# Rotary embedding of q and k: one pass over both, or one pass for each half

**Profiler page.** One profiled execution on the slowest core, in us unless ns is written; L12 is line 12 of the kernel. 1 busy time (PEld: TensorE's weight loads), 2 busy tenths in 40 slices (PEclk: granted clock), 3 DMA queues, 4 the chain that ended last, 5 costly groups with the idle time before them and its releaser, 6 DMA issues.

```text
span 2939.0 us, 70309 instructions
## 1 busy us (share of the span) xinstructions
PE 2567.4 (87%) x27016; PEld 2046.1 (70%) x27016; DVE 1919.5 (65%) x3364; ACT 1701.0 (58%) x4821; POOL 1176.2 (40%) x732
## 2 busy tenths in 40 slices
PE   4888988888859998999989998999878898888985
PEld 3676767677647776777767776777657677777774
DVE  5777666666456665666656665666667776666663
ACT  3666666666635554555545554555456766676663
POOL 5878767676430000000010000000088876767671
PEclk7999999999979999999999999999979999999998
DMA  4111111111010000000000000000001111111111
GB/s 116 31 33 29 27 32 28 31 27 30 20 41 9 7 4 9 9 8 7 1 13 8 7 4 13 9 7 4 1 21 31 32 28 30 27 30 29 31 29 35
DMA packets 81798, 65.28 MB, mean 22 GB/s; under 512 B 38983, under 2 KB 64371, under 8 KB 81523
## 3 DMA queue, kind: packets, MB, share of 16 engines
q1 hardware_dynamic: 81523, 61.57, 8.6%
HBM read 10.17 MB, written 2.10 MB: 4 GB/s over the span
## 4 chain that ended last, share of the span: by engine, by line
PE 69%; ACT 12%; issue 8%; DVE 7%; DMA 1%; SPq 1%; POOL 0%; DVEq 0%; POOLq 0%; ACTq 0%
PE ps_z L895 8%; PE ps_qk L862 7%; ACT probs L487 6%; PE ps_z L339 5%; PE ps_z L289 4%; PE ps_v L881 4%; PE ps_s L316 4%; PE ps_qk L245 4%; PE ps_t L356 3%; PE ps_v L245 3%; PE ps_w L920 3%; PE ps_t L326 3%; PE ps_w L911 2%; PE ps_w L925 2%; DVE ca_nmax L1216 2%
## 5 line engine op out<-in xcount | busy, mean ns | idle before, releaser
L770 POOL TENSOR_TENSOR rn<-ss,minus_half 128x16 f32<-128x16 f32 x128 | 373.7, 2919 | 149.8 <-DVE ss L659 148.5
L487 ACT ACTIVATE probs<-ps_s,nmax 128x128 f32<-128x128 f32 x1024 | 359.9, 382 | 47.6 <-DVE nmax L670 46.8
L1055 ACT COPY ca_pt<-ps_t 128x128 f32<-128x128 f32 (+3 forms) x384 | 163.2, 425 | 332.1 <-PE ps_t L881 332.1
L764 POOL TENSOR_TENSOR t<-t 128x1024 f32<-128x1024 f32 x128 | 303.6, 2372 | 107.6 <-DVE t L647 107.5
L895 PE MATMUL ps_z<-ca_pt,va 128*64 128x128 f32 x4608 | 307.2, 278 | 0.9 <-DVE ca_z L1194 0.9
L862 PE MATMUL ps_qk<-qm 64*128 64x512 f32 (+2 forms) x1152 | 278.5, 367 | 5.8 <-ACT ca_p L1079 5.8
L862 PE MATMUL ps_s<-qm 64*128 64x512 f32 (+2 forms) x1152 | 278.3, 367 | 0.0
L895 PEld LDWEIGHTS ps_z<-ca_pt,va 128*64 128x64 f32 x4608 | 246.4, 137 | 43.9 <-issue 37.5
L1305 POOL TENSOR_SCALAR xn<-x,ca_mv,ca_rstd 128x128 f32<-128x128 f32 x32 | 24.9, 793 | 620.4 <-PE ps_qk L936 620.3
L602 POOL TENSOR_TENSOR ln_ve<-ln_mv,eps_t 128x4 f32<-128x4 f32 x16 | 3.2, 201 | 638.8 <-DVE ln_mv L595 638.7
L1079 ACT ACTIVATE ca_p<-ps_qk,ca_nmax 128x128 f32<-128x128 f32 (+7 forms) x256 | 189.9, 742 | 117.5 <-DVE ca_nmax L1216 114.9
(11 more groups left out here) (194 smaller groups left out, 6957.5 us busy)
## 6 DMA issues: line engine op xcount, KB each, us to landing
v_mix<-v_cur SPq DMA_DIRECT2D x248, 128.0 KB, 2.3
m_cur<-m_sb SPq DMA_DIRECT2D x32, 256.0 KB, 2.5
h<-y SPq DMA_DIRECT2D x32, 128.0 KB
h<-y SPq DMA_DIRECT2D x32, 127.0 KB
result<-x SPq DMA_DIRECT2D x4, 512.0 KB, 4.2
x<-in_x_in SPq DMA_DIRECT2D x4, 448.0 KB, 7.2
cos_t<-in_rot_cos SPq DMA_DIRECT2D x2, 512.0 KB, 5.7
sin_t<-in_rot_sin SPq DMA_DIRECT2D x2, 512.0 KB, 6.1
```

The source lines that it names most:

```text
L487: e = sc.activation(probs[:, h, :], ps_s[:, P * h:P * h + P], ACT.Exp, bias=nmax[:, v % 2, h:h + 1], accum_out=rsum[:, v % 2, h:h + 1])
L764: g.tensor_tensor(t1[:, s % 2, :, :, :], t1[:, s % 2, :, :, :], t2[:, :, :, :], ALU.add)\
L770: g.tensor_tensor(rn[:, :], ss[:, :], minus_half[:, :], ALU.pow).then_inc(S["powered"], 1)
```

**Starting point.**

| | before |
|---|---|
| time, median of 3 runs | 2938.36 us (2934.64 to 2943.01) |
| the profiled execution, its time / its span | 2940.89 us / 2939.0 us |
| mean granted clock of TensorE | 0.962 |
| busy: PE / DVE / ACT / POOL | 2567.4 (87%) / 1919.5 (65%) / 1701.0 (58%) / 1176.2 (40%) us |
| chain that ended last: PE / ACT / issue / DVE | 69% / 12% / 8% / 7% |

**Computes.**

```python
x = x + 0.5 * stack(layernorm(x))
x = x + causal_attention(layernorm(x))
x = x + 0.5 * stack(layernorm(x))

def layer(x, wqkv, qs, ksc, wo, lg, lb, w1, b1, w2, b2):   # the stack is two of these
    q, k, v = split(shift_token(x) @ wqkv, 3)              # 8 heads of 64
    q, k = l2norm(q) * qs, l2norm(k) * ksc
    q = q * cos * scale + rotate_half(q) * sin * scale     # rotary_xpos
    k = k * cos / scale + rotate_half(k) * sin / scale
    x = x + local_attention(q, k, v) @ wo                  # windows of 64, own and previous
    h = layernorm(shift_token(x)) * lg + lb
    a, g = split(h @ w1 + b1, 2)
    return x + (a * gelu(g)) @ w2 + b2
```

**Modification.** PE signals `qk_made` after each half (first q, then k). ACT squares each half in an operation of its own. DVE rotates each half with a cosine and two sine multiplications of half the size: q when its square is there, then comes the copy of the transposed queries `q_out` and the addition of the attention's output, then k. The waits of PE for free banks of `ps_qk` are counted by halves too. The semaphore `rot_cos`, for which nothing waited, is gone.

```diff
@@ -171,7 +171,7 @@
             ln_stats ln_aggr ln_veps ln_rstd ln_out
             wqkv_hi wqkv_ready w1_hi w1_ready b1_folded b1_ready
             zeroed row_zeroed turned_in h_hi h_ready
-            qk_made squared rot_cos rot_sin rotated summed clamped powered scaled
+            qk_made squared rot_sin rotated summed clamped powered scaled
             q_turned k_turned q_ready k_ready s_made max_ready exp_done inverted
             p_lo_turned p_hi_turned pt_lo pt_hi v_made v_ready z_made z_normed z_turned z_ready
             o_made y1_ready
@@ -254,10 +254,10 @@
                             pe.wait_ge(S["u_done"], HC * (N + i - 3) + 2)
                         if i % T == 0:
                             pe.wait_ge(S["wqkv_ready"], 3 * lay + 3)
-                    wait(pe, S["squared"], U + s)
-                    wait(pe, S["rot_sin"], U + s)
-                    project(ps_qk[:, 0:BANK], 0, k)
-                    project(ps_qk[:, BANK:2 * BANK], 1, k).then_inc(S["qk_made"], 1)
+                    for c_ in range(2):
+                        wait(pe, S["squared"], 2 * (U + s - 1) + c_ + 1)
+                        wait(pe, S["rot_sin"], 2 * (U + s - 1) + c_ + 1)
+                        project(ps_qk[:, BANK * c_:BANK * c_ + BANK], c_, k).then_inc(S["qk_made"], 1)
 
                 def project_v():
                     wait(pe, S["v_ready"], U + s)
@@ -369,8 +369,8 @@
                         if m % T == 0:
                             pe.wait_ge(S["w1_ready"], DEPTH)
                     if j == 1 and unit(s):
-                        pe.wait_ge(S["squared"], U + s + 1)
-                        pe.wait_ge(S["rot_sin"], U + s + 1)
+                        pe.wait_ge(S["squared"], 2 * (U + s + 1))
+                        pe.wait_ge(S["rot_sin"], 2 * (U + s + 1))
                     if j == 2 and unit(s - 2):
                         pe.wait_ge(S["exp_done"], U + s - 1)
                     for c_, dst in enumerate(wide_banks(j)):
@@ -462,10 +462,11 @@
             for s in range(-1, SLOTS):
                 i, k = divmod(s, B)
 
-                def square():
-                    act.wait_ge(S["qk_made"], U + s + 1)
+                def square(c_):
+                    act.wait_ge(S["qk_made"], 2 * (U + s) + c_ + 1)
                     wait(act, S["summed"], U + s)
-                    sc.activation(sq[:, :, :, :], ps_qk[:, :], ACT.Square).then_inc(S["squared"], 1)
+                    sc.activation(sq[:, c_, :, :], ps_qk[:, BANK * c_:BANK * c_ + BANK],
+                                  ACT.Square).then_inc(S["squared"], 1)
 
                 def k_out(v):
                     first = 2 * (v // B % 2)
@@ -515,7 +516,8 @@
                     place_tile(0)
                     continue
                 if unit(s):
-                    square()
+                    square(0)
+                    square(1)
                 if unit(s - 2):
                     k_out(s - 2)
                 if unit(s - 3):
@@ -632,26 +634,23 @@
                     v.tensor_copy(q_t[:, u % 2, :, :], ps_t[:, :].rearrange("p (j t) -> p j t", j=PAIRS))\
                      .then_inc(S["q_ready"], 1)
 
-                def rotate_cos():
-                    dve.wait_ge(S["squared"], U + s + 1)
+                def rotate(c_):
+                    half = DH // 2
+                    src = ps_qk[:, BANK * c_:BANK * c_ + BANK].rearrange("p (h d) -> p h d", h=HEADS)
+                    dve.wait_ge(S["squared"], 2 * (U + s) + c_ + 1)
                     wait(dve, S["k_turned"], U + s - 1)
-                    v.tensor_tensor(t1[:, s % 2, :, :, :], ps_qk[:, :].rearrange("p (c h d) -> p c h d", c=2, h=HEADS),
-                                    cos_t[:, i, :, :].unsqueeze(2).broadcast_to([P, 2, HEADS, DH]),
-                                    ALU.mult).then_inc(S["rot_cos"], 1)
-
-                def rotate_sin():
+                    v.tensor_tensor(t1[:, s % 2, c_, :, :], src,
+                                    cos_t[:, i, c_, :].unsqueeze(1).broadcast_to([P, HEADS, DH]), ALU.mult)
                     wait(dve, S["rotated"], U + s)
-                    half = DH // 2
-                    src = ps_qk[:, :].rearrange("p (c h d) -> p c h d", c=2, h=HEADS)
                     for lo, hi in ((0, half), (half, 0)):
                         rot = v.tensor_tensor(
-                            t2[:, :, :, lo:lo + half], src[:, :, :, hi:hi + half],
-                            sin_t[:, i, :, lo:lo + half].unsqueeze(2).broadcast_to([P, 2, HEADS, half]),
+                            t2[:, c_, :, lo:lo + half], src[:, :, hi:hi + half],
+                            sin_t[:, i, c_, lo:lo + half].unsqueeze(1).broadcast_to([P, HEADS, half]),
                             ALU.mult)
                     rot.then_inc(S["rot_sin"], 1)
 
                 def sum_squares():
-                    dve.wait_ge(S["squared"], U + s + 1)
+                    dve.wait_ge(S["squared"], 2 * (U + s + 1))
                     wait(dve, S["powered"], U + s)
                     v.tensor_reduce(ss[:, :], sq[:, :, :, :].rearrange("p c h d -> p (c h) d"),
                                     AX.X, ALU.add).then_inc(S["summed"], 1)
@@ -717,16 +716,16 @@
                     continue
                 if unit(s - 3):
                     invert(s - 3)
+                if unit(s):
+                    rotate(0)
                 if unit(s - 2):
                     q_out(s - 2)
-                if unit(s):
-                    rotate_cos()
                 if unit(s - 4):
                     add_attention(s - 4)
+                if unit(s):
+                    rotate(1)
                 if k == 0 and tile(i - 2):
                     hidden_stats(i - 2)
-                if unit(s):
-                    rotate_sin()
                 if unit(s - 2):
                     row_max(s - 2)
                 if unit(s - 3):
@@ -760,7 +759,7 @@
                 i, k = divmod(s, B)
 
                 def add_rotated():
-                    pool.wait_ge(S["rot_sin"], U + s + 1)
+                    pool.wait_ge(S["rot_sin"], 2 * (U + s + 1))
                     g.tensor_tensor(t1[:, s % 2, :, :, :], t1[:, s % 2, :, :, :], t2[:, :, :, :], ALU.add)\
                      .then_inc(S["rotated"], 1)
```

**Estimate beforehand.** TensorE was taken to set the pace in the stacks, waiting for ScalarE's exponentials in k = 2 and 3. Losses of 3.8 us a tile over 31 tiles, 118 us, less some 6 for overlap, gave about 3050 us, between 3010 and 3090.

**Outcome.** Change in run time: +6.3%.

| | before | after |
|---|---|---|
| time, median | 2938.8 us (2934.64 to 2943.01, 4 runs) | 3130.55 us (3104.5 to 3140.67, 4 runs) |
| ratio after to before | | 1.0635 (95% interval 1.0602 to 1.0668) |
| profiled execution, time / span | 2940.89 / 2939.0 us | 3104.5 / 3102.6 us |
| mean granted clock, profiled | 0.962 | 0.955 (the other three: 0.944, 0.948, 0.946) |
| chain: PE / ACT / DVE / issue | 69 / 12 / 7 / 8% | 58 / 17 / 13 / 9% |

The account below looks back on a forecast made before the run.

Parts of the forecast that it names:

- the queries are ready late and TensorE loses: Stacks: queries copied behind half the rotation are ready at 2413.5; TensorE loses 1.1 us in k = 0 and k = 1.
- a less favourable risk: TensorE's clock: longer gaps bring it down more often and the loss grows; no amount given, chance of slower overall 0.94.
- The size of the waits: Score waits: 1.1 us in k = 0 and k = 1, 0.9 in k = 2, 0.7 in k = 3; 3.8 a tile.
- the early projection of q buys nothing: VectorE's first half must not overwrite `t1` before unit s-2's transposes read it, ending about 2411.54; no gain.
- The gains that the forecast weighed against the loss: In the stacks, about 0.5 us gained on the copy of k and 0.2 us on the row maximum.

**Why the prediction was right about the cause and wrong about the size.**

The main cause of the loss is the place of the copy of the transposed queries: on VectorE it now stands behind half of the rotation, and TensorE, which needs it for the scores, stands still for 1.2 to 1.3 us in nearly every one of the 128 units. That idle time grew from 24.1 to 171.2 us. With the copy alone put back ahead of the half the kernel took 2946.5 us, as before (ratio 1.0018, interval 0.9998 to 1.0037); with the unsplit cosine alone moved ahead of the copy in the kernel before it took 3125.16 us. This main step of the forecast held: "the queries are ready late and TensorE loses". The Trainium skill, in "PSUM — Partial Sum Buffer", section "Engine vs sequencer instructions", says that the queues of ScalarE, VectorE and GpSimd are strictly first in, first out; the trace agrees, for the copy, whose transposes into `ps_t` had ended at 2582.85, ran at 2584.66, right behind the half.

The total was forecast as 3050 us, between 3010 and 3090, and was 3130.55. Of the 192 us of loss, about 130 are idle time that TensorE gained in the stacks (forecast: 112), about 45 the clock (forecast: nothing), and some 17 to 22 lie between the stacks, where the change edits nothing (forecast: nothing). These parts come from different executions, so that they add up is no proof of each. In the profiled execution, the fastest of the four, 163.6 us of longer span were 130 us of new idle time in the stacks, 15 between them, and 19 of longer busy time of TensorE, from the lower clock.

The step that failed is the clock. The forecast named it as "a less favourable risk" and gave it no time in the sum. The new gap of 1.3 us follows closely on an older one: in slots k = 2 and k = 3 TensorE first waits for `z_t`, the attention's output that it projects out, works 1.2 us, and then waits again for the queries. In one tile of the second stack the granted clock behind these waits was 0.62 in a stretch of 4 us and 0.50 in one of 6 us, where the same tile before had one of 4 us at 0.60. With three more sets of mask matmuls in the gap, which move no other work, the clock was 0.964 to 0.972 instead of 0.944 to 0.955, and the time fell from 3130.55 to 3085.52 us. So the clock is about 45 us of the loss; the runs with the filled gap spread over 41 us, so this is rough. What is left, 3085.52 - 2939.97 = 146 us at about the clock of before (0.962 to 0.967), holds two things. In the profiled executions with the filled gap and before, the stacks with their ends account for 122 of the 139 us between them, and the stretch between the stacks for the other 17. Why a tile falls to the low clock isn't shown: the two waits are alike in nearly every tile of the changed kernel, and yet in its profiled execution the clock stayed full in most tiles of the first stack and in the last eight of the second. What is shown is that with the second wait filled the clock fell less often. The Trainium skill, in "TensorE: Matmul & The Clock Gate", section "What's actually happening", puts it that "the default state is throttled, and activity releases the throttle"; the filled gap agrees, since work that nobody needs made the kernel faster. Of the four runs of the changed kernel, which spread over 36 us, the one with the highest clock (0.955) was the fastest and the one with the lowest (0.944) the slowest; those of before spread over 8 us.

The size of the waits fell short too, forecast at 3.8 us a tile and 118 us in all, less 6 us for overlap. The idle time before the scores grew by 147 us, 4.6 us a tile; TensorE's other waits in the stacks shrank by 13 us together, so that its idle time there grew by 130. In k = 0 and k = 1 the forecast had 1.1 us and the trace shows 1.22 in most tiles, where there was none before; in k = 2 it had 0.9 and idle time grew from 0.29 to 1.32. The half and the copy were sized well (1.25 + 0.69 us forecast, 1.26 + 0.68 measured); what was left out are the tenths between the end of the transposes and the start of the cosine (0.11 in one slot k = 1), between the start of the square and the cosine (0.71 in one slot k = 2, where 0.61 was reckoned), and between the copy and the scores (0.05). The largest miss is k = 3, where the forecast had an estimate of 0.7 us: idle time grew from 0.18 on average to 1.32. In 11 tiles before, projecting out ran there at the low clock (1.7 to 2.1 us) and left no idle time; after, it ran at full clock (1.16 us) in every tile but the first of each stack.

The forecast also said that the early projection of q buys nothing, since the half must wait until `t1` has been read by the transposes, in k = 0 and in k = 1. That holds in k = 1 alone: with a third buffer of `t1` (3070.62 us) the scores of k = 1 came 0.96 us earlier and those of the other slots did not. In k = 0 the half waits for its square, which ScalarE begins late, behind the load of a table. The timeline after shows it; q was projected by 2569.67:

```profile
2569.41 1.28 ACT L544 ACT_TABLE_LOAD   x1
2570.70 0.20 ACT L544 ACTIVATE warm<-eps_t 128x1 f32<-128x1 f32 x1
2570.81 1.06 ACT L468 ACTIVATE sq<-ps_qk 128x512 f32<-128x512 f32 x2
```

The half then started at 2571.42, as soon as the square of q was made. The size came out alike for another reason. The gains that the forecast weighed against the loss (an earlier copy of k, an earlier maximum) did not show: in a slot k = 2 the copy of k began 0.96 us after the square, where it was 0.91 before, and with the loss taken away by putting the copy back, the split kernel is no faster than before.

One piece stays open. In the profiled executions the stretch between the stacks, most of it the causal part that the change does not touch, took 1393.2 us after and 1371.6 us before. TensorE was busy there for 6.8 us more (130 against 109 us at 1.2 GHz) and idle for 14.8 us more; weight loads of the causal part (L861 after, L862 before) waited 55.4 us on nothing that the profile shows, against 38.1 us. With the gap filled the stretch took 1388.9 us, with the copy put back 1378.2 us, with the unsplit cosine moved 1370.2 us, and with the third buffer 1371.6 us, so it doesn't go with the place of the copy.

**What to carry to other kernels.**

An engine's idle time is free only for work that stands behind everything others wait for: before an operation is moved ahead of another in a queue that runs in order, ask which of the two has the more urgent reader, and if the early one can really start (here it waited for a buffer or for its own input). Where a change adds gaps on the matmul engine, give the clock an amount in the sum and in the range, not only a mention as a risk; here it was about 45 of 192 us. And look at the clock in many tiles before reading it off one: here one tile showed the scores at 1.93 us, while their average over all such slots had hardly moved.

**What the runs showed of the hardware.**

- 1,536 added matmuls made a kernel 45 us faster, with the granted clock at 0.964 to 0.972 instead of 0.944 to 0.955. The scores behind the second gap took 1.07 us on average instead of 1.28.
- With the same waits in nearly every tile of one execution, TensorE had the 1.2 GHz clock for 27.3 us in one stack and for 68.1 us in the other, whose code does the same work.
- A cosine multiplication of 128x1024 elements took 1.22 us and one of 128x512 0.69 us, so that the split raised its busy time from 156.7 to 175.8 us; this cost no time that can be measured.
- Of 163.6 us by which the profiled span grew, 144.3 us were idle time of TensorE, the engine that sets the pace, and 19.3 us longer busy time, while it spent 51 us more at 1.2 GHz.
